# Coupling's low parts made on GpSimd in six pieces, one coefficient's weights as doubled copies, and the scales' row loaded from ScalarE's queue

## What was changed

VectorE's loop over the three low parts is removed. ScalarE now makes, for the first and the third coefficient, the high part and also the scaled float32 matrix (`scaled`; for the third it overwrites `coup`). GpSimd subtracts the high part from it in three pieces of 704, 672 and 672 elements for each of the two coefficients. Each piece first waits for `setup_link`, which VectorE's two integer operations of a unit count up; piece by piece that is the start of the scale operation in the units 5 to 10. The second coefficient is twice the first, and ScalarE makes its two parts as doubled copies of the first one's. The load of the scales' row is issued by ScalarE's queue and not by SyncE's.

```diff
+assert COEF[1] == 2 * COEF[0]
+MADE = [0, 2]
+LOW_CUTS = [0, 704, 1376, 2048]
+LOW_PIECES = len(LOW_CUTS) - 1
...
         coup = sb("coup", [P, KT, N])
+        scaled = [sb("scaled", [P, KT, N]), coup]
...
-                sp.dma_start(sc[0:1, :, :], scales.unsqueeze(0)).then_inc(scales_in, 16)
                 load_unit(0)
...
                 nc.gpsimd.memset(mhalf[:, :], -0.5)
+                for i, n in enumerate(MADE):
+                    pool.wait_ge(coup_hi, 2 * (i + 1))
+                    for piece in range(LOW_PIECES):
+                        u = UNITS - LOW_PIECES * len(MADE) + LOW_PIECES * i + piece
+                        pool.wait_ge(setup_link, 2 + 2 * (u + 1))
+                        c = slice(LOW_CUTS[piece], LOW_CUTS[piece + 1])
+                        nc.gpsimd.tensor_tensor(flat(wscan[:, n, 1])[:, c], flat(scaled[i][:, :, :])[:, c],
+                                                flat(wscan[:, n, 0])[:, c], ALU.subtract).then_inc(coup_low, 1)
...
             def _(act):
+                nc.scalar.dma_start(sc[0:1, :, :], scales.unsqueeze(0)).then_inc(scales_in, 16)
                 nc.scalar.preload_act_table(ACT.Silu)
...
                 act.wait_ge(coup_in, 16)
-                for n, coef in enumerate(COEF):
+                for i, n in enumerate(MADE):
                     nc.scalar.activation(wscan[:, n, 0], coup[:, :, :], ACT.Copy,
-                                         scale=coef * S).then_inc(coup_hi, 1)
+                                         scale=COEF[n] * S).then_inc(coup_hi, 1)
+                    nc.scalar.activation(scaled[i][:, :, :], coup[:, :, :], ACT.Copy,
+                                         scale=COEF[n] * S).then_inc(coup_hi, 1)
+                act.wait_ge(coup_hi, 1)
+                nc.scalar.activation(wscan[:, 1, 0], wscan[:, 0, 0], ACT.Copy, scale=2.0)
+                act.wait_ge(coup_low, LOW_PIECES)
+                nc.scalar.activation(wscan[:, 1, 1], wscan[:, 0, 1], ACT.Copy, scale=2.0)
...
                 nc.vector.scalar_tensor_tensor(with_p[:, :], p_rows, P_ALL, sum_r[:, 0], ALU.mult, ALU.add)
-                for n, coef in enumerate(COEF):
-                    dve.wait_ge(coup_hi, n + 1)
-                    nc.vector.scalar_tensor_tensor(wscan[:, n, 1], coup[:, :, :], coef * S, wscan[:, n, 0],
-                                                   ALU.mult, ALU.subtract)
```

More of the change, by code:

```diff
@@ L263, in program, with flat @@
         local_ps = scan_ps[:, 2 * APART:4 * APART].rearrange("p (h r) -> p h r", h=2)[:, :, 0:HB]
+        def flat(tile):
+            return tile.rearrange("p k n -> p (k n)")
         def halves(tile):
@@ L280, in program @@
         coup_hi = sem("coup_hi")
+        coup_low = sem("coup_low")
         sums_set = sem("sums_set")
```

## The program it belongs to

```python
def _derivative(q, p, drive, coupling, bias):
    i_couple = jnp.tanh(q) @ coupling.T
    dq = q - q ** 3 / 3.0 - p + drive + i_couple + bias
    dp = EPSILON * (q + ALPHA - BETA * p)
    return (dq, dp)
...
dq1, dp1 = _derivative(q, p, drive, coupling, bias)
dq2, dp2 = _derivative(q + 0.5 * DT * dq1, p + 0.5 * DT * dp1, drive, coupling, bias)
dq3, dp3 = _derivative(q + 0.5 * DT * dq2, p + 0.5 * DT * dp2, drive, coupling, bias)
dq4, dp4 = _derivative(q + DT * dq3, p + DT * dp3, drive, coupling, bias)
q_next = q + DT / 6.0 * (dq1 + 2 * dq2 + 2 * dq3 + dq4)
...
vals = _FP4_LUT[nib.astype(jnp.int32)].reshape(out_f, in_p * 8)     # dequantised weights
gate_up = jnp.einsum('bsh,oh->bso', x, w_gu)
h = jax.nn.silu(gate) * up
y = jnp.einsum('bsi,hi->bsh', h, w_down)
return y / jnp.sqrt(jnp.mean(y * y, axis=-1, keepdims=True) + EPS)
```

## Baseline

| | before |
|---|---|
| time, median of 3 | 1503.43 us (1503.01 to 1503.76) |
| the profiled execution's own time | 1503.53 us |
| its span | 1501.7 us |
| VectorE busy | 1449.4 us (97%) |
| TensorE busy | 1429.6 us (95%) |
| ScalarE busy | 719.2 us (48%) |
| GpSimd busy | 12.5 us (1%) |
| scan's first tanh | 59.93 us after the span's start |

### Profiler output for the unedited kernel

One profiled execution on the slowest core, in us unless ns is written; L12 is line 12 of the kernel. 1 busy time (PEld: TensorE's weight loads), 2 busy tenths in 40 slices (PEclk: granted clock), 3 DMA queues, 4 the chain that ended last, 5 costly groups with the idle time before them and its releaser, 6 DMA issues.

```text
span 1501.7 us, 90826 instructions
## 1 busy us (share of the span) xinstructions
PE 1429.6 (95%) x37025; PEld 1399.2 (93%) x37025; DVE 1449.4 (97%) x11277; ACT 719.2 (48%) x4836; POOL 12.5 (1%) x39
## 2 busy tenths in 40 slices
PE   2477999999999999999999999999999999999998
PEld 0366999999999999999999999999999999999998
DVE  6999999999999999999999999999999999999991
ACT  2144445445454554545455454555455555545541
POOL 0000000000000000000000000000000000000000
PEclk9999999999999999999999999999999999999999
DMA  9200000000000000000000000000000000000000
GB/s 222 50 7 14 4 8 7 9 20 4 25 4 22 7 6 23 4 25 4 22 8 5 24 4 25 4 22 8 4 25 4 25 4 22 8 4 25 4 22 22
DMA packets 11942, 28.41 MB, mean 19 GB/s; under 512 B 1537, under 2 KB 5889, under 8 KB 11393
## 3 DMA queue, kind: packets, MB, share of 16 engines
q1 hardware_dynamic: 11522, 22.60, 6.0%
HBM read 18.40 MB, written 4.19 MB: 15 GB/s over the span
## 4 chain that ended last, share of the span: by engine, by line
PE 88%; DVE 8%; issue 0%; ACT 0%; POOLq 0%; DVEq 0%; POOL 0%; ACTq 0%
PE scan_ps L538 51%; PE gu_ps L301 22%; PE y_ps L313 14%; DVE th L610 1%; DVE q_stage L648 1%; DVE with_q L604 1%; DVE q_sq L614 1%; DVE scan_ps L622 1%; DVE q_stage L646 1%; DVE q_cub L617 1%; DVE p_part L604 1%; DVE with_p L604 0%; DVE q_raw L648 0%; DVE q_raw L646 0%; DVE hist L633 0%
## 5 line engine op out<-in xcount | busy, mean ns | idle before, releaser
L538 PE MATMUL scan_ps<-th,wscan 128*128 128x32 f16 (+1 forms) x32768 | 1006.1, 175 | 31.4 <-ACT th L576 31.1
L538 PEld LDWEIGHTS scan_ps<-th,wscan 128*128 128x128 f16 x32768 | 924.6, 96 | 49.1 <-ACT th L576 40.0
L576 ACT ACTIVATE th<-q_stage 128x16 f16<-128x16 f32 x1536 | 318.7, 207 | 524.3 <-DVE q_stage L646 524.3
L301 PE MATMUL gu_ps<-hist,wffn 128*128 128x128 f32 x2816 | 503.1, 284 | 0.0
L301 PEld LDWEIGHTS gu_ps<-hist,wffn 128*128 128x128 f32 x2816 | 393.8, 192 | 0.0
L610 DVE TENSOR_TENSOR th<-t,th 128x16 f16<-128x16 f32 x2048 | 357.9, 175 | 0.4 <-ACT t L578 0.2
L313 PE MATMUL y_ps<-wffn,h 128*128 128x128 f32 x1408 | 323.6, 313 | 0.0
L578 ACT ACTIVATE t<-q_stage 128x16 f32<-128x16 f32 x1536 | 306.2, 199 | 0.0
L313 PEld LDWEIGHTS y_ps<-wffn,h 128*128 128x128 f32 x1408 | 209.5, 189 | 0.4 <-DVE h L329 0.4
L576 ACT ACTIVATE th<-q_raw 128x16 f16<-128x16 f32 x512 | 106.2, 208 | 202.1 <-DVE q_raw L646 174.8
L379 ACT ACTIVATE sum_r<-dr,constant 128x64 f32<-128x64 f32 x528 | 174.3, 333 | 18.1 <-DMA dr<-drive 18.1
(11 more groups left out here) (36 smaller groups left out, 554.8 us busy)
## 6 DMA issues: line engine op xcount, KB each, us to landing
raw<-packed SPq DMA_DIRECT2D x11, 768.0 KB, 11.6
dr<-drive SPq DMA_DIRECT2D x34, 128.0 KB, 2.7
xres<-x SPq DMA_DIRECT2D x16, 256.0 KB, 3.5
out<-osb SPq DMA_DIRECT2D x16, 256.0 KB, 2.9
coup<-coupling_t SPq DMA_DIRECT2D x1, 1024.0 KB, 13.0
sc<-scales SPq DMA_DIRECT2D x1, 33.0 KB
q_raw<-cond_t SPq DMA_DIRECT2D x1, 16.0 KB, 5.6
bias<-bias_t SPq DMA_DIRECT2D x1, 2.0 KB, 6.2
```

Source lines behind the costliest of these rows:

```text
L301: i = nc.tensor.matmul(gu_ps[b][:, half * P:(half + 1) * P], wffn[:, u, j * P:(j + 1) * P], hist[1 - f.parity][:, kt].rearrange("p t b -> ...
L538: i = nc.tensor.matmul(to if both else to[:, 0], wscan[:, w, part, kt, cols], moving if both else moving[:, 0], start=first, stop=last, sk ...
L576: nc.scalar.activation(th[s % 2][:, c, 0, :], q[:, c, :], ACT.Tanh, scale=1.0 / S).then_inc(now.tanh_hi, 1)
```

## Timing with the edit

New time over old: 0.9951, so close to no change.

The changed kernel takes 1496.30 us (median of 5 runs, 1495.45 to 1497.45); the kernel before, run beside it, takes 1503.76 us (1503.01 to 1504.88). The ratio of the two is 0.9951, with a 95% interval of 0.9939 to 0.9962. The profiled execution's own time is 1496.29 us, with a span of 1494.5 us.

What follows compares the result with a forecast made beforehand. Before the scan VectorE was taken as the bound, its three subtractions delaying the opening barrier. A gain of 6.7 us, less 0.2 us for spilling pieces, with 0 for the queue, gave 1496.9 us, range 1495.8 to 1499.6.

Steps and rivals of the forecast that it cites:

- VectorE's last operation sets the scan's start: Before the scan: the opening barrier waits for VectorE's three low-part subtractions, 6.69 us; taking them off gains 6.7 us.
- GpSimd fits if it is at most 2.2 times as slow per element: Units 5 to 10: a 704-element piece, 0.78 us at VectorE's rate, fits beside a 1.75 us scale operation under this condition.
- ScalarE's copies stay off the path: Set-up: ScalarE's copied high part ends near 36.5 us, its copied low part near 43.6 us, neither on the path.
- The 0.2 us for pieces that spill over: End of set-up: 0.2 us taken off the 6.7 us gain for GpSimd pieces that spill over.
- The strongest way to the other side: Set-up: GpSimd's pieces and VectorE's operations slow each other, each of six costing VectorE about 1.2 us, giving 1503.9 us.
- the scales' row in another queue is worth 0: Early loads: the other queue frees 0.4 us ahead of VectorE's first loads, swallowed by the wait for data: 0.
- the wait for a unit's words swallows a head start: Unpacking: VectorE waits 2.15 us for a unit's words at 30.47 us, so the 0.4 us freed earlier gains 0.

## Looking back

### Why the prediction was right

The kernel became 7.5 us faster (1503.76 to 1496.30 us), where 6.5 us and 1496.9 us had been forecast. The main cause is that VectorE's three subtractions of the low parts, 6.69 us in which no other engine worked, no longer stand between the unpacking and the barrier that opens the scan: from VectorE's last small operation to the scan's first tanh 7.16 us became 0.55 us, 6.61 us less, and the scan behind it kept its 1441.8 us. The other 0.57 us by which the scan started earlier lie in the waits for loads during the unpacking and were not forecast: the first unit that waits for its words (unit 5) started at 30.47 us before and at 29.90 us after, but at 29.90 to 31.06 us in five profiles of kernels with the same early loads. The same changed kernel, run again on another chip, was 6.0 us faster than the kernel before (1497.92 against 1503.90 us). So the traces show the change to be worth 6.61 us, and that the first comparison came out at 7.5 us is in part luck.

- That VectorE's last operation sets the scan's start was right. With the doubled copies alone, and two subtractions left on VectorE, that stretch was 4.98 us. So in this stretch the doubled copies of one coefficient are worth 2.18 us and the move of the other two to GpSimd 4.43 us. That kernel took 1502.15 us against 1503.71 us, 1.6 us less, and its profile has unit 5 starting 0.6 us later than before.
- That GpSimd fits if it is at most 2.2 times as slow per element as VectorE was right: 704 elements took 1.53 us, where VectorE's rate of 2.28 us for 2048 gives 0.78 us, so it is 1.95 times as slow. The prediction gave no rate for GpSimd: it named the condition, and left open whether it would be met. The Trainium skill, in "GPSIMD Engine Reference", section "Elementwise — side-by-side cycle accounting", has 4497 ns for a float32 addition of 2048 elements; by proportion, an estimate, 1.55 us for 704, and this case's trace agrees with its 1.53 us, for a subtraction with one float16 input.
- That ScalarE's copies stay off the path was right: the last one ended at 42.83 us, where 43.6 us was reckoned.
- The 0.2 us for pieces that spill over was not needed: the last piece ended at 52.03 us, 0.17 us before VectorE's last small operation, and VectorE's operations kept their lengths to the nanosecond in the mean.
- The strongest way to the other side, that pieces and VectorE's operations hold each other up at about 1.2 us for each of six pieces, is real and depends on which operation a piece meets. With the same pieces moved beside VectorE's integer operations the kernel took 1504.03 us, no faster than the kernel before at 1503.71 us: six integer operations lasted 1.15 us longer each. With the waits for VectorE's units taken away it took 1501.11 us. Beside the scale operation the price to VectorE was zero. So the gain needs the timing, and the prediction did not say why the scale operation is safe and the integer ones are not, nor where its 1.2 us came from; that this is close to the 1.15 us measured beside another operation is luck. The Trainium skill has the rule in "SBUF — State Buffer", section "Who interferes with whom": VectorE and GpSimd share one pair of ports to SBUF, and whoever starts first holds it for the whole instruction; a VectorE instruction with at most one SBUF input and not in a two-port mode leaves it alone, and `tensor_scalar` can enter such a mode. The traces agree in the main: the scale operation, with one input in SBUF and one in PSUM, kept 1.75 us beside a piece, while the integer operation (a `tensor_scalar`) went from 0.96 to 2.10 us and ended 0.82 us after the piece, 0.14 us sooner than if it had been held up entirely. No trace here shows which mode an operation ran in, and no run changed the scale operation's inputs, so which of its properties makes it safe is not shown.
- That the scales' row in another queue is worth 0 cannot be told from the scatter of the loads. The profile after shows 0.57 us ahead of unit 5, but the changed kernel profiled again had unit 5 at 30.93 us, later than before (30.47 us); on one chip it took 1497.92 us against 1497.27 us with the row put back. The reason given, that the wait for a unit's words swallows a head start, was not what happened: VectorE's first operation and unit 5 moved together. The load of unit 5 is issued only when VectorE has unpacked unit 1, and in all eight profiles that was 8.53 or 8.54 us after VectorE's first operation (17.21 less 8.67 us before, 16.86 less 8.32 us after), so a head start does reach that load. From there to unit 5 it took 13.04 to 13.66 us. The DMA engines were busy all the time from unit 0 to unit 5, moving 245 GB/s before and 251 GB/s after. The head start itself was small and uncertain: the bias load, on which VectorE's first operation waits, was started 0.4 us earlier, but SyncE's issue of it took 1.67 to 2.49 us in the five profiles with the row in ScalarE's queue and 0.43 us in the three with it in SyncE's, so it ended 0.8 to 1.7 us later, and VectorE began at 8.32 to 8.90 us against 8.67 to 8.78 us. Why the issue takes longer, and what else decides when the load lands, stays open.

### What to carry to other kernels

Work that stands alone between two stages is worth its full length, and an idle engine half as fast can take it for nothing if it ends in the shadow of work that stays. On GpSimd the shadow has to be chosen by the kind of VectorE operation: here beside a scale operation that reads PSUM it was free, and beside integer `tensor_scalar` operations in SBUF it cost VectorE 1.15 us per piece, 6.9 us in all, and took back the whole gain. A difference of half a microsecond in one profile, ahead of the edit and behind loads from memory, should be profiled again before it is given a cause.

### What the runs showed of the hardware that had not been expected

GpSimd's subtraction and VectorE's integer operation did not slow each other in proportion; they took turns, in order of issue. The one issued second ended 0.82 us (VectorE, 0.96 us without a piece) or 1.32 us (GpSimd, 1.46 us beside a scale operation) after the end of the first, so about 0.14 us of each overlapped the other.

With one load issued from ScalarE's queue beside SyncE's first loads, SyncE's issue of the bias load was 1.24 to 2.06 us longer (1.67 to 2.49 us in five profiles, against 0.43 us in three).
